# A wait of TensorE for its own product ahead of the first q and k run, from the fifth group on

### Which function is being tuned?

```python
h = jnp.maximum(_layernorm(x, axis=-1), 0.0)
# layer 0: 12 heads of 32, bias = adj + adj
q, k, v = h @ Wq.T, h @ Wk.T, h @ Wv.T + bv
scores = q @ k.T * 384 ** -0.5 + 2 * adj      # per head; rows of zeros only give p = 0
p = softmax(scores)
x = x + (p @ v) @ Wo.T + bo
h = jnp.maximum(_layernorm(x, axis=-1), 0.0)
# layer 1, twice (l = 0, 1)
u_left  = h @ (h @ W_left[l].T).T / sqrt(384)
u_right = h @ (h @ W_right[l].T).T / sqrt(384)
u = u_left on and above the diagonal of adj, u_right below (by adj transposed)
a = exp(u) * adj;  a = a / (a.sum(2) + 1e-10)
h = relu(_layer_norm(a @ (h @ W_lin[l].T + b_lin[l])))
x = x + h
```

### What was edited?

Ahead of its first q and k run (QK0), from group 4 on, TensorE also waits until the semaphore of PV0's bank shows that PV0 of the group before has been written. TensorE raises that semaphore itself, with the last matmul of PV0. `wait_filled(eng, job, g)` is `eng.wait_ge(full(job), fill_turn[job, g])`.

```diff
@@ -509,6 +509,9 @@
                     k = int(step[2])
                     wait_drained(pe, "T1a", g)
                     wait_drained(pe, "T1b", g)
+                    if k == 0 and g > 3:
+
+                        wait_filled(pe, "PV0", g - 1)
                     outs = [(WQ, 0), (WQ, 1), (WQ, 2), (WK, 0), (WK, 1), (WK, 2)][2 * k:2 * k + 2]
                     project(step, g, outs, hA)
```

### Where does the old version spend its time?

The page is one execution under the profiler, slowest core; times in us unless marked ns, Lnnn a source line. Parts: engine busy times, 40 slices in busy tenths (PEclk is TensorE's granted clock), DMA queues, the critical chain, the costliest instruction groups (busy, mean ns, idle before and its releaser), DMA issues.

```text
span 1493.4 us, 40282 instructions
## 1 busy us (share of the span) xinstructions
PE 1433.1 (96%) x14464; PEld 1396.6 (94%) x14464; DVE 1247.3 (84%) x4619; ACT 903.2 (60%) x2027; POOL 507.5 (34%) x921
## 2 busy tenths in 40 slices
PE   5799999999999999999999999999999999999884
PEld 4799999999999999999999999999999999999874
DVE  7688888888888888888888888888888888888863
ACT  7456666565666665666655666656566666566531
POOL 4113343323333323333423334332333342333322
PEclk9899999999999999999999999999999999999996
DMA  7313232213322223323122332222233222242200
GB/s 237 61 33 69 58 68 47 58 47 65 68 58 53 52 52 60 69 58 68 38 59 56 65 59 68 48 55 51 65 69 58 57 49 53 60 68 58 54 12 11
DMA packets 235682, 89.37 MB, mean 60 GB/s; under 512 B 206784, under 2 KB 235200, under 8 KB 235488
## 3 DMA queue, kind: packets, MB, share of 16 engines
q1 hardware_dynamic: 234912, 85.63, 27.2%
q0 software_dynamic: 576, 1.18, 0.2%
HBM read 23.86 MB, written 12.58 MB: 24 GB/s over the span
## 4 chain that ended last, share of the span: by engine, by line
PE 89%; DVE 3%; DMA 2%; ACT 2%; issue 1%; SPq 1%; POOL 1%; DVEq 0%; ACTq 0%; POOLq 0%
PE bank L468 77%; PE bank L474 4%; PE bank L541 4%; PE bank L529 2%; DMA pT<-prob_parts 2%; PE bank L548 1%; ACT prob L634 1%; SPq L453 1%; DVE prob_parts L827 0%; PE bank L560 0%; ACT prob_parts L644 0%; DVE work L856 0%; DVE work L859 0%; DVE weights L718 0%; DVE c_sb L752 0%
## 5 line engine op out<-in xcount | busy, mean ns | idle before, releaser
L468 PE MATMUL bank<-h,weights 128*128 128x256 f32 x3456 | 425.1, 280 | 3.9 <-DVE h L882 2.3
L468 PEld LDWEIGHTS bank<-h,weights 128*128 128x128 f32 x3456 | 412.5, 190 | 4.9 <-issue 4.9
L634 ACT ACTIVATE prob<-prob,rmin 128x128 f32<-128x128 f32 x768 | 243.9, 393 | 3.4 <-DVE rmin L793 3.4
L468 PE MATMUL bank<-weights,h 128*128 128x384 f32 x1152 | 228.2, 342 | 0.0
L468 PE MATMUL bank<-hA,weights 128*128 128x256 f32 x1728 | 219.6, 283 | 4.9 <-DVE rmin L793 2.7
L468 PEld LDWEIGHTS bank<-hA,weights 128*128 128x128 f32 x1728 | 212.2, 190 | 5.7 <-DVE rmin L793 3.1
L604 ACT ACTIVATE n<-bank 128x512 fp32r<-128x512 f32 x192 | 113.6, 593 | 145.0 <-PE bank L468 144.3
L468 PEld LDWEIGHTS bank<-weights,h 128*128 128x128 f32 x1152 | 194.2, 188 | 6.2
L932 POOL TENSOR_SCALAR less_mean_gnn<-mv_gnn 128x2 f32<-128x2 f32 x64 | 31.2, 487 | 423.2 <-DVE mv_gnn L710 423.2
L793 DVE CUSTOM_DVE_ANT_0 prob<-bank,adj_sb 128x128 f32<-128x128 f32 x768 | 171.6, 286 | 0.0
L705 DVE TENSOR_TENSOR n<-bank,n 128x512 fp32r<-128x512 f32 x192 | 128.8, 685 | 34.6 <-ACT n L604 29.8
(11 more groups left out here) (103 smaller groups left out, 2453.7 us busy)
## 6 DMA issues: line engine op xcount, KB each, us to landing
x_sb<-x SPq DMA_DIRECT2D x32, 384.0 KB, 3.2
out<-x SPq DMA_DIRECT2D x32, 384.0 KB, 2.7
adj_sb<-adj SPq DMA_DIRECT2D x32, 128.0 KB, 2.1
pT<-prob_parts SPq DMA_TRANSPOSE x256, 2.8
x<-w SPq DMA_DIRECT2D x3, 576.0 KB, 8.5
prob<-w SPq DMA_DIRECT2D x2, 576.0 KB, 4.7
prob_parts<-w SPq DMA_DIRECT2D x2, 576.0 KB, 5.7
pT<-w SPq DMA_DIRECT2D x2, 576.0 KB, 6.7
```

Source lines behind the costliest of these rows:

```text
L468: mm = pe.matmul(out, lhsT, rhs, start=(n == 0), stop=(n == len(pairs) - 1))
L634: e = act.activation(prob[:, a * C + h // HC, :], prob[:, a * C + h // HC, :], ACT.Exp, bias=rmin[:, j, h:h + 1], scale=-1.0)
```

### How fast was the old version?

| what | before |
|---|---|
| time, median of 3 | 1497.42 us (1493.91 to 1497.61) |
| time of the profiled execution | 1495.52 us |
| span of the profiled execution | 1493.4 us |
| TensorE matmul busy | 1433.1 us (96%) |
| TensorE weight load busy | 1396.6 us (94%) |
| VectorE busy | 1247.3 us (84%) |
| ScalarE busy | 903.2 us (60%) |
| GpSimd busy | 507.5 us (34%) |
| share of TensorE in the chain that ended last | 89% |

### What was predicted before the run?

TensorE, busy all 44.00 us, was taken to bound the kernel; a load 0.27 us late plus 0.09 us exposure, 0.36 us in 28 groups, gives 10 us at most, 7 at 0.25, taken as 9: 1506.4 us, range 1501.8 to 1510.5.

### Faster or slower?

Run time went up by 0.63%.

| what | before | after |
|---|---|---|
| time, median | 1497.42 us (5 runs, 1493.91 to 1497.61) | 1505.13 us (5 runs, 1504.76 to 1506.58) |
| span of the profiled execution | 1493.4 us | 1503.1 us |
| TensorE matmul busy | 1433.1 us | 1439.4 us |
| VectorE busy | 1247.3 us | 1247.0 us |
| ScalarE busy | 903.2 us | 903.2 us |

The kernel became slower: the ratio of the times is 1.0063, with a 95% interval of 1.0052 to 1.0075, which is 9.4 us, 7.8 to 11.2. The medians lie 7.7 us apart, at the lower edge of that interval: of the five executions before, three lie near 1497.5 us and two near 1494.3, and the median is one of the upper three.

A forecast was written before the change was run, and what follows sets the result against it.

The forecast's parts named there:

- TensorE has no slack, so a delay isn't absorbed.: In the repeating stretch, 700 to 744 us, TensorE is busy all 44.00 us, so a delay there moves the end.
- The signal takes 0.14 us to VectorE and 0.05 to 0.14 us back to TensorE, and the load starts 0.27 us late.: Seam before the first q and k run: its first weight load waits for the signal, starting 0.27 us late.
- The load is then exposed, 0.09 us more from its start to the end of the first matmul.: Behind that seam: load 0.19 plus matmul 0.28 make 0.47 us, where it is 0.38 now; 0.09 us more.
- So 0.25 to 0.36 us a round, 9 us in all.: Over 28 groups: 0.36 us each gives 10 us at most, 0.25 gives 7 us; 9 us was taken.
- Nothing downstream gives it back.: Other engines get 0.3 us more per group, but TensorE had no wait for them to shorten.
- The way to no change: a signal given as the last matmul starts, 0.15 us a round.: At the seam only the 0.15 us overlap is lost: 4.2 us, 1501.6 us; chance of within 0.3%: 0.13.

### Why was the prediction right: the direction and the place, with one term of the sum mis-sized?

**The main cause.** TensorE works for all of its time in the round (44.00 of 44.00 us before), so what it loses is lost to the kernel. The wait takes away the overlap between two runs: the first weight load of the q and k run has to stay back until the last matmul of the product with the values has ended and its signal has come. The load starts 0.12 us after that end and not 0.17 us ahead of it; the matmuls behind it start 0.30 us later, 0.28 us a round are left, and 28 rounds make 7.8 us. The medians lie 7.7 us apart, but that they meet so closely is partly luck, as the ratio of the times stands for 9.4 us (7.8 to 11.2) and the two profiled executions differ by 9.7 us, of which 1.9 us lie in a tail at a lower granted clock. That it is this and not the wait instruction was shown on the chip: with the same 28 waits placed behind the fourth matmul of the q and k run, when the signal is long back, the kernel took 1494.53 us against 1494.59 us without any; placed behind the first matmul, the waits cost 0.11 us a round and 3.9 us in all; a wait for the first q and k run put ahead of the second, in place of the one for the product with the values, costs 0.39 us a round and 11 us in all.

- *TensorE has no slack, so a delay isn't absorbed.* It held. The 27 rounds from the first changed seam on took 7.7 us more, against 27 x 0.28 = 7.6.
- *The signal takes 0.14 us to VectorE and 0.05 to 0.14 us back to TensorE, and the load starts 0.27 us late.* The size held: 0.12 us, and 0.29 us late. But not all of the 0.12 us is the signal's way: with the wait placed behind the first matmul, the load that waits starts 0.06 us behind the same end.
- *The load is then exposed, 0.09 us more from its start to the end of the first matmul.* This term was wrong. The sum of load and matmul, 0.19 + 0.28 us, was set against the 0.38 us read before the change, but the first matmul starts 0.03 us behind its load and lasts 0.35 us with the load running under it, so it is 0.38 us again. The seam behind the short matmuls of the product with the values had this exposure already: first and second matmul of the q and k run start 0.204 us apart before and 0.191 us after. At a seam between two runs of long matmuls, where the first and second matmul start 0.117 us apart without a wait, such a wait makes it 0.194 us, 0.08 us more.
- *So 0.25 to 0.36 us a round, 9 us in all.* It came to 0.28 us a round, near the lower end, since the exposure was no new cost; that makes 7.8 us, with 7.7 us between the medians.
- *Nothing downstream gives it back.* It held to 0.02 us a round for this change. It is no rule: with a second wait of the same kind in the round, between the product of the second graph and the output projection, the 36 matmuls of the q and k runs took 4.33 us and not 4.49, and the two waits cost 0.43 us a round in place of 0.56 to 0.60.
- *The way to no change: a signal given as the last matmul starts, 0.15 us a round.* It didn't happen; the q and k run started 0.149 us after the printed end at each of the 28 seams.

The wait doesn't touch the order of any engine, and the busy time of VectorE and ScalarE stayed within 0.3 us.

Two passages of the Trainium skill bear on the seam. "TensorE: Matmul & The Clock Gate", section "What happens when you issue a matmul", says that the drain of one matmul overlaps the filling of the next in a stream, and that an isolated one can't hide it; its section "Single matmul latency" gives (398 + N) / 2.4 ns at the full clock for a bf16 matmul of N columns, by which I estimate 180 ns for the 33 columns of these f16 ones. The trace agrees: the profile prints 177 ns for one, and in the stream 36 of them take 1.07 us. "Perfetto Trace Analysis", section "Tensor Engine Instruction (MATMUL, LD_WEIGHTS)", says that the profile's end of a matmul is an estimate, and that the semaphore is raised only when PSUM has acknowledged the data. The trace agrees in kind: the semaphore event stands 0.014 us behind the printed end, and the waiting load starts 0.12 us behind it, behind short matmuls and long ones alike.

### What carries over to other kernels?

A wait of an engine for its own last instruction, where that engine is the bottleneck and its instructions overlap, costs the overlap plus the time until the next load starts, 0.30 us here at each seam, even though it moves no work. It is free as soon as enough work stands between the instruction and the wait: one matmul of 256 columns hid nearly two thirds of it, four hid all. So if the order that the wait keeps allows it, put the wait some matmuls behind the seam; and before adding up the price of an uncovered weight load, look whether the seam already paid it.

### What did the runs show that was not expected?

The 36 matmuls of the two q and k runs have two speeds, 4.49 us and 4.33 us from the first start to the last end, so 118 or 113 ns from one to the next, at a granted clock of 1.00. Before, 3 of the 28 seams show the quick one, and after, 5 of 28, each behind a delay of TensorE ahead of the product with the values; an example is this seam of the kernel after (timeline):

```profile
435.48 1.06 PE L544 MATMUL bank<-v,pT 128*128 128x33 f16 x36 [0.76 <-DMA pT<-prob_parts]
436.69 4.33 PE L468 MATMUL bank<-hA,weights 128*128 128x256 f32 x36
```

A delay does not always bring it: before, 2 of 5 such delays were followed by the slow speed, and after, 4 of 9. With the second wait of the round in place, 25 of the 28 seams show the quick speed, and the 3 slow ones stand behind a delay. So a delay can be paid back in part, 0.15 us a round, by matmuls elsewhere, and it can also cost that much more. What makes the difference was not tried and stays open.
